# The clamp of an eigenvector recurrence off its dependent chain, and one QL sweep moved from the LSTM stage to the dense experts

## The chip, the core and the metric

The kernel runs on one core of a Trainium2 chip. The metric is the device time of one execution in microseconds, smaller is better. The core has a matrix engine (TensorE, PE in the rows; PEld is its weight load), a vector engine (VectorE, DVE), an activation engine (ScalarE, ACT), GpSimd (POOL) and SyncE (SP), which issues most DMAs. Each works through its own instructions in order, and they wait for one another on semaphores.

## The reference, cut to what matters

```python
x = x + L0_gnn(layernorm(x), adj, ...)   # two graph layers, then an LSTM over windows of 1, 2, 3, 4 nodes
x = x + L0_ffn(layernorm(x), ...)        # 32 small experts (128 -> 32 -> 128), one per token
x = x + L1_gnn(layernorm(x), adj, ...)   # graph layer in the eigenvector basis U
x = x + L1_ffn(layernorm(x), ...)        # 8 experts (128 -> 512 -> 128), two per token

def _L1_gnn_ref(features, A, W1, b1, W2, b2):
    deg = jnp.sum(A, axis=0) + jnp.sum(A, axis=1) - jnp.diagonal(A)
    d_inv_sqrt = jnp.where(deg > 0, jax.lax.rsqrt(deg), 0.0)
    L_norm = d_inv_sqrt[:, None] * (jnp.diag(deg) - A) * d_inv_sqrt[None, :]
    _, U = jnp.linalg.eigh(L_norm)
    agg = jnp.einsum('mn,bnd->bmd', U.T, features)
    ...
```

The activations are 128 graphs of 64 nodes with 128 features. The eigenvectors U of one 64x64 matrix are needed before the second graph layer can mix its tokens.

## The kernel before, in words

The activations stay in on-chip memory (X). Each engine has one program, and the eigenproblem is spread over the earlier stages as work for the vector engine:

- **First graph layers** (0 to about 250 us): the vector engine reduces the matrix to tridiagonal form while TensorE does the two graph layers (lines 788 to 834).
- **LSTM** (about 257 to 651 us): for window lengths p = 1 to 4, TensorE makes gates (lines 1662 and 1669), ScalarE applies the sigmoids and tanhs (1429, 1435), the vector engine forms cell and hidden state (992 to 1003). Two halves, u = 0 and 1, alternate. Before each of the vector engine's steps `beside_lstm` (line 970) lays some pieces of the eigenproblem: a piece is a few instructions of a QL sweep over leaves of 16 (`leaf_sweeps`, 688 to 786, 31 pieces to a sweep) and, as long as a pass lasts, one step of a Sturm count that brackets all 64 eigenvalues (`halves`, 868 to 911, 71 steps to a pass). How many pieces have been laid is kept proportional to the "room" of the steps passed. `BESIDE_LSTM = (5, 4, 4, 4)` says that there are four passes, with 5, 4, 4 and 4 sweeps.
- **Router of the first experts** (about 652 to 751 us), without eigenproblem work.
- **Dense experts** (about 752 to 1058 us): TensorE runs all 32 experts over the 16 tiles in four groups of four tiles (`experts`, 1715 to 1737), three in a hardware loop and the fourth after it. Beside the first three the vector engine does the last two passes, in hardware loops (`bisect_and_sweep`, 913). `BESIDE_FFN = ((1, 9), (1, 8))` gives a loop of one round with nine sweeps in its body and then another of one round with eight, so the code of the two stands one after the other.
- **Between the third and the fourth group** TensorE waits for a request of the vector engine (line 1742), multiplies the 64 eigenvalues out to a matrix for it (1743), and waits until that has been read (1744, `rows_read`; given at 1066), because the fourth group writes the same bank. Only then the fourth group starts.
- **Beside the fourth group** the vector engine computes the eigenvectors: a recurrence over the 64 rows from both ends (1110 to 1118), scans, normalisation and signs (1120 to 1187). After the fourth group TensorE serves two more requests (1750 to 1753) and the second graph layer begins (1785), then the routed experts to the end.

The recurrence's step, for three matrices and both ends at once (6 numbers in each of 64 partitions):

```python
ch(v.tensor_tensor(V6[:, :, :], ends(RR, i - 1), ends(NE3, i), ALU.mult))
ch(v.tensor_tensor(ends(QQ, i), ends(QQ, i), V6[:, :, :], ALU.add))
ch(v.reciprocal(V6[:, :, :], ends(QQ, i)))
ch(v.tensor_scalar(ends(RR, i), V6[:, :, :], 1e15, -1e15, ALU.min, ALU.max))
```

`ch` issues an instruction and makes the vector engine wait for its end. `ch.made` only counts it, and `ch.wait` waits for it later. GpSimd adds each finished tile of the dense experts to X (line 518) and before that splits the weights of the routed experts (509, 511).

Of the kernel before, what the change touches and what calls it, by code (L numbers as in the profile page):

```python
# [17 lines left out]
ALU = mybir.AluOpType  # L18
# [5 lines left out]
NODES = 64  # L24
# [26 lines left out]

SHIFTS = 24

BESIDE_LSTM = (5, 4, 4, 4)
SWEEP_PIECES = 31
BESIDE_FFN = ((1, 9), (1, 8))
LEAF = 16
BIG = 2.0 ** 100
HALF_EXPONENT = float(0x1fbd1df5)
# [25 lines left out]
def build(nc, xT, xrows, adj, adjT, wg, bg0, bg1, wihT, whhT, bih, bhh, rwT, rb, f0w1, f0b1, f0w2, f0b2,  # L85
          g1w, g1b1, g1b2, wgate, bgate, f1w1, f1w2, f1b, out):
    with ExitStack() as ctx:
        def sb(name, shape, dt=F32):
            return ctx.enter_context(nc.sbuf_tensor(name, shape, dt))
# [151 lines left out]
        REC = sb("REC", [P, SHIFTS])  # L241
        CNT = sb("CNT", [P, SHIFTS])
        ZZ = sb("ZZ", [NODES, 2, NODES])
        V6 = sb("V6", [NODES, 3, 2])
        AE = sb("AE", [NODES, 3])
        SC3 = sb("SC3", [NODES, 3, 3])
        lf = sb("lf", [NODES, 43, LEAF + 1])
# [299 lines left out]
        def _(dve):  # L547
            v = nc.vector
            ch = Chain(dve, eig_v)
# [363 lines left out]
            def bisect_and_sweep(passes, sweeps):  # L913
                with dve.Fori(0, passes):
                    st = Chain(dve, sturm_v)
                    lc = Chain(dve, leaf_v)
                    st.restart()
                    lc.restart()
                    counting = halves(st)

                    def sturm_step():
                        next(counting, None)

                    for _ in leaf_sweeps(lc, sweeps):
                        sturm_step()
                    for _ in counting:
                        pass
# [23 lines left out]
            def passes_beside_lstm():  # L951
                st = Chain(dve, sturm_v)
                lc = Chain(dve, leaf_v)
                for sweeps in BESIDE_LSTM:
                    counting = halves(st)
# [8 lines left out]
            def room(p, t):  # L964
                return 3 if t == 0 else 7 if p == 3 else 10
# [4 lines left out]
            def beside_lstm(p, t):  # L970
                rooms[0] += room(p, t)
                due = SWEEP_PIECES * sum(BESIDE_LSTM) * rooms[0] // all_room
                while laid[0] < due:
# [83 lines left out]

            for passes, sweeps in BESIDE_FFN:
                bisect_and_sweep(passes, sweeps)
# [15 lines left out]
            def three(k, per=1):  # L1075

                return SCRATCH[LOW, k * 3 * NODES:(k + per) * 3 * NODES].rearrange("p (m j) -> p m j", m=3)

            D3, E3, P3, NE3, QQ, RR = three(0), three(1), three(2), three(3, 2), three(5, 2), three(7, 2)
# [26 lines left out]
            def ends(t, i):  # L1106

                return t[:, :, i:2 * NODES - i:last - 2 * i]

            for i in range(NODES):  # L1110
                if i:
                    ch(v.tensor_tensor(V6[:, :, :], ends(RR, i - 1), ends(NE3, i), ALU.mult))
                    ch(v.tensor_tensor(ends(QQ, i), ends(QQ, i), V6[:, :, :], ALU.add))
                if i < NODES - 1:
                    ch(v.reciprocal(V6[:, :, :], ends(QQ, i)))
                    ch(v.tensor_scalar(ends(RR, i), V6[:, :, :], 1e15, -1e15, ALU.min, ALU.max))
                else:
                    ch(v.memset(ends(RR, i), 0.0))

# [785 lines left out]
```

## Time and profile before

| | us |
|---|---|
| median of 3 runs (lowest, highest) | 1587.33 (1586.61, 1589.1) |
| profiled execution, its own time | 1588.17 |
| its span, first to last instruction | 1586.4 |
| PE busy, DVE busy | 1286.2 (81%), 1210.5 (76%) |

How to read it: the profile is one execution. Its page cuts the span in 40 slices of 39.66 us and gives each engine's busy share in tenths. A row of the chain names the work that ended last, followed back from the end; a row of a timeline gives start, duration, engine, line and operation, in brackets how long the engine had been idle and what ended that. A matmul of the source stands as two or more records, because its operands are 32-bit.

### The profile page before, as it was taken

The page shows a single profiled execution, that of the slowest core. Times are in us where ns is not written, and L with a number is a line of the kernel's source. Part 1 is how long each engine was busy: PE and PEld are TensorE (multiplying, and loading weights), DVE is VectorE, ACT ScalarE, POOL GpSimd, SP SyncE. Part 2 cuts the span into 40 slices and gives each one's busy share as a digit, 9 for nine tenths or more (in the row PEclk, how much of TensorE's full clock was granted, in tenths as well). Part 3 has the DMA queues.
Part 4 walks back from the last instruction along what each step waited for, and adds up shares of the span by engine and source line. Part 5 has one row for each costly group of instructions (what it writes and reads, how often), then busy time and mean ns, then how long its engine had stood idle before and what let it go on. Part 6 is the DMA issues. An engine that isn't in the chain of part 4 may idle for free.

```text
span 1586.4 us, 20899 instructions
## 1 busy us (share of the span) xinstructions
PE 1286.2 (81%) x4822; PEld 802.8 (51%) x4822; DVE 1210.5 (76%) x6213; ACT 679.5 (43%) x1364; POOL 377.8 (24%) x401
## 2 busy tenths in 40 slices
PE   4767766888787878798999999998887179999970
PEld 3656653333454333576333333337776158878860
DVE  7888887988988789546999997855666248888864
ACT  2333324754454433222333333324334068888860
POOL 1000000000000011304400000000777626666660
PEclk8555556999999988888999999998888579999995
DMA  9339920000000000001300000000111257777749
GB/s 346 103 129 337 334 90 0 0 0 1 0 0 0 1 1 0 1 0 69 145 1 0 1 0 0 1 2 6 54 54 53 87 153 248 248 238 246 246 153 322
DMA packets 82506, 145.54 MB, mean 92 GB/s; under 512 B 17408, under 2 KB 57504, under 8 KB 81376
## 3 DMA queue, kind: packets, MB, share of 16 engines
q1 hardware_dynamic: 73312, 125.53, 24.4%
q0 software_dynamic: 9088, 18.89, 3.4%
q8 instruction: 30, 0.49, 0.1%
q14 instruction: 76, 0.62, 0.1%
HBM read 76.34 MB, written 67.99 MB: 91 GB/s over the span
## 4 chain that ended last, share of the span: by engine, by line
PE 60%; DVE 24%; POOL 5%; ACT 4%; issue 4%; DMA 2%; SPq 1%; ACTq 0%; POOLq 0%; DVEq 0%
PE PS L1732 8%; PE PS L1722 7%; PE PS L1669 6%; PE PS L1662 5%; PE PS L1825 4%; PE PS L1827 4%; PE PS L1826 4%; POOL slots L535 4%; PE PS L1724 3%; PE PS L1760 2%; PE PS L1605 2%; PE PS L1770 2%; PE PS L1701 1%; ACT SQ L1429 1%; PE PS L1546 1%
## 5 line engine op out<-in xcount | busy, mean ns | idle before, releaser
L1662 PE MATMUL PS<-Hh,WL 128*128 x504 | 213.3, 573 | 40.3 <-ACT CX L1429 20.6
L542 POOL DMA_INDIRECT shares_out<-NXT,SEND x156 | 159.7, 1024 | 116.2 <-DVE NXT L1335 78.3
L497 POOL TENSOR_TENSOR X<-X,Hh 128x512 f32<-128x512 f32 x16 | 26.1, 1665 | 631.6 <-DVE Hh L1003 631.6
L1662 PEld LDWEIGHTS PS<-Hh,WL 128*128 128x128 f32 x504 | 100.1, 202 | 147.9 <-issue 134.2
L1466 ACT ACTIVATE CX<-PS,B 128x512 f32<-128x512 f32 x128 | 87.3, 686 | 189.0 <-PE PS L1724 188.9
L1669 PE MATMUL PS<-NX,WL 128*128 128x512 f32 (+1 forms) x288 | 123.7, 576 | 29.0 <-DVE NX L1003 29.0
L535 POOL DMA_INDIRECT slots<-XROW,SLOT x128 | 123.1, 962 | 89.3 <-DVE SLOT L1252 47.0
L1732 PE MATMUL PS<-CX,W 128*128 128x512 f32 x256 | 141.9, 641 | 0.0
L1352 DVE TENSOR_TENSOR HIDL<-NX,HIDH 128x512 fp32r<-128x512 f32 x156 | 108.9, 698 | 42.6 <-ACT NX L1524 38.8
L1722 PE MATMUL PS<-Hh,W 128*128 (+1 forms) x256 | 133.2, 602 | 1.2 <-ACT WL L1447 0.9
L1523 ACT ACTIVATE HIDH<-PS,BT 128x512 fp32r<-128x512 f32 x156 | 107.7, 690 | 35.3 <-PE PS L1827 24.0
L1429 ACT ACTIVATE CX<-PS,BLS 128x512 f32<-128x512 f32 (+1 forms) x126 | 76.5, 635 | 96.3 <-PE PS L1669 62.7
L1429 ACT ACTIVATE SQ<-PS,BLS 128x512 f32<-128x512 f32 (+1 forms) x126 | 76.8, 640 | 69.1 <-PE PS L1669 60.1
L1524 ACT ACTIVATE NX<-PS,BT 128x512 f32<-128x512 f32 x156 | 106.3, 681 | 0.0
L1669 PEld LDWEIGHTS PS<-NX,WL 128*128 128x128 f32 x288 | 57.7, 204 | 90.8 <-issue 41.7
L1605 PE MATMUL PS<-QB,YQ 64*128 64x64 f32 (+42 forms) x128 | 38.8, 391 | 70.2 <-DVE QB L824 68.2
L1378 ACT ACTIVATE sc<-sc,eps_c 128x1 f32<-128x1 f32 (+1 forms) x63 | 18.6, 295 | 172.3 <-DVE sc L796 169.4
L518 POOL TENSOR_TENSOR X<-X,SQ 128x512 f32 x16 | 20.4, 1272 | 266.5 <-ACT SQ L1472 266.5
L1722 PEld LDWEIGHTS PS<-Hh,W 128*128 128x128 f32 x256 | 46.7, 190 | 63.8 <-issue 63.3
L1605 PEld LDWEIGHTS PS<-QB,YQ 64*128 64x128 f32 x128 | 30.3, 293 | 86.2 <-DVE QB L824 83.2
L1567 PE MATMUL PS<-MIX_A,SQ 128*128 128x128 f32 x256 | 63.7, 429 | 8.2 <-DVE SQ L584 7.6
L1825 PE MATMUL PS<-XH,W1T 128*128 128x512 f32 x156 | 65.9, 422 | 2.4 <-DVE XL L1313 1.4
(466 smaller groups left out, 3023.5 us busy)
## 6 DMA issues: line engine op xcount, KB each, us to landing
slots<-LG SPq DMA_DIRECT2D x30, 1188.0 KB, 15.1
W1T<-wsplit SPq DMA_DIRECT2D x39, 512.0 KB
W2T<-wsplit SPq DMA_DIRECT2D x39, 512.0 KB, 4.2
XR<-slots SPq DMA_DIRECT2D x39, 264.0 KB, 2.8
XROW<-shares_out SPq DMA_DIRECT2D x16, 512.0 KB, 7.8
X<-xT SPq DMA_DIRECT2D x4, 1024.0 KB, 10.3
W<-f1w SPq DMA_DIRECT2D x2, 2048.0 KB, 12.3
wsplit<-W1T SPq DMA_DIRECT2D x8, 512.0 KB, 2.7
```

Source lines behind the costliest of these rows:

```text
L535: g.indirect_dma_start(slots, bass.IndirectOffsetOnAxis(ap=SLOT[:, h, j:j + 1], axis=0), XROW[:, h * G1 + u, q, :], None).then_inc(S["f1", ...
L542: g.indirect_dma_start(shares_out, bass.IndirectOffsetOnAxis(ap=SEND[:, k % SENDS, q:q + 1], axis=0), BACK[:, k % 2, q * P:(q + 1) * P], N ...
L1352: v.tensor_tensor(HIDL[:, j % RING, :], NX[:, j % RING, :], HIDH[:, j % RING, :].bitcast(F32), ALU.subtract)\
L1429: last = a(GT[u][:, k, 0:cols], PS[:, 4 * u + k, 0:cols], ACT.Tanh if k == 2 else ACT.Sigmoid, bias=BLS[:, p - 1, k:k + 1])
L1523: a(HIDH[:, j % RING, :], PS[:, 1 + j % 3, :], ACT.Gelu, bias=BT[:, k % 4, c:c + 1])
L1524: a(NX[:, j % RING, :], PS[:, 1 + j % 3, :], ACT.Gelu, bias=BT[:, k % 4, c:c + 1]).then_inc(S["f1", "act"], 1)
L1605: mm(PS[:, 0, i:NODES], YQ[:, 0:1].broadcast_to([NODES, P]), QB[0:NODES, i:], start=True, stop=True)\
L1662: ins = mm(wide(PS[:, 4 * u + k, :], p), WIH[:, p - 1, k, :], window(p, i, u, t), start=True, stop=(t == 0))
L1669: mm(wide(PS[:, 4 * u + k, :], p), WHH[:, p - 1, k, :], wide(HS[:, u, :], p), start=False, stop=True).then_inc(L[p, "gate"], 1)
L1722: mm(PS[:, k % 4, :], W10[:, c, :], Hh[:, tok(g * GROUP + u)], start=True, stop=False)
L1732: mm(PS[:, 4 + u, :], W20[:, c, :], CX[:, j % 4, :], start=(c == 0), stop=False)\
L1825: mm(out, wh, xh, start=start, stop=False)
```

## The change

The LSTM stage gets 16 sweeps instead of 17 (the first pass has four instead of five), laid over the same steps. The dense experts get 18 instead of 17: one loop of two rounds with nine sweeps in its body takes the place of two loops of one round.

The recurrence's new step multiplies the unclamped reciprocal, clamped from above inside the same instruction, and stores the clamped one (RR), which is needed only after the recurrence, beside it. A second scratch tensor V7 keeps the product. Each step has four instructions as before, of which three wait for one another.

```diff
-    BESIDE_LSTM = (5, 4, 4, 4)
+    BESIDE_LSTM = (4, 4, 4, 4)
-    BESIDE_FFN = ((1, 9), (1, 8))
+    BESIDE_FFN = ((2, 9),)
...
-        V6 = sb("V6", [NODES, 3, 2])
+        V6, V7 = sb("V6", [NODES, 3, 2]), sb("V7", [NODES, 3, 2])
...
             for i in range(NODES):
                 if i:
-                    ch(v.tensor_tensor(V6[:, :, :], ends(RR, i - 1), ends(NE3, i), ALU.mult))
-                    ch(v.tensor_tensor(ends(QQ, i), ends(QQ, i), V6[:, :, :], ALU.add))
+                    term = ch.made(v.scalar_tensor_tensor(V7[:, :, :], V6[:, :, :], 1e15, ends(NE3, i), ALU.min, ALU.mult))
+                    v.tensor_scalar(ends(RR, i - 1), V6[:, :, :], 1e15, -1e15, ALU.min, ALU.max)
+                    ch.wait(term)
+                    ch(v.scalar_tensor_tensor(ends(QQ, i), V7[:, :, :], 1e30, ends(QQ, i), ALU.min, ALU.add))
                 if i < NODES - 1:
                     ch(v.reciprocal(V6[:, :, :], ends(QQ, i)))
-                    ch(v.tensor_scalar(ends(RR, i), V6[:, :, :], 1e15, -1e15, ALU.min, ALU.max))
                 else:
                     ch(v.memset(ends(RR, i), 0.0))
```

## Rows read from the trace of the kernel before

**Rows 1.** Stretches by stage: us, busy time of each engine, PEclk, DMA share, GB/s
```profile
256.50:651.00 394.50, 327.96 (x792) 157.86 (x792) 333.61 (x1880) 191.92 (x327) 14.23 (x8) 0.93 0.00 0
751.50:981.00 229.50, 229.03 (x504) 76.22 (x504) 209.72 (x1519) 77.52 (x120) 32.34 (x31) 1.00 0.07 28
981.00:1061.00 80.00, 77.69 (x177) 26.08 (x176) 62.96 (x351) 26.60 (x41) 6.83 (x11) 1.00 0.00 1
```
**Rows 2.** Timeline of PE between the third and the fourth group of experts
```profile
981.14 0.32 PE L1743 MATMUL PS<-ident,VC 64*64 64x64 f32 x2
981.83 1.12 PE L1722 MATMUL PS<-Hh,W 128*128 128x512 f32 x2 [0.36 <-DVEq L1066]
```
**Rows 3.** Timeline of DVE at the same place
```profile
975.72 0.14 DVE L1064 COPY VC<-sc 64x1 f32<-64x1 f32 x1
981.50 0.22 DVE L1065 TENSOR_SCALAR TMP<-PS 64x64 f32<-64x64 f32 x1 [5.64 <-PE PS L1743]
```
**Rows 4.** Timeline of DVE at the end of the eigenvectors
```profile
1055.06 0.25 DVE L1187 TENSOR_SCALAR ZZ<-SCRATCH,sc 64x64 f32<-64x64 f32 x1
1059.38 0.22 DVE L1188 COPY ZZ<-PS 64x64 f32<-64x64 f32 x1 [4.08 <-PE PS L1750]
```
**Rows 5.** Chain that ended last, LSTM stage: first and last vector piece of a sweep
```profile
266.22 0.08 DVE lf L700
...
650.96 0.17 DVE lf L770
```
**Rows 6.** Timeline of DVE beside the dense experts: sweeps start with L696
```profile
745.34 0.17 DVE L696 TENSOR_TENSOR lf<-lf 64x15 f32<-64x15 f32 x1 [0.41 <-DVE ONE L1019]
...
804.69 0.17 DVE L696 TENSOR_TENSOR lf<-lf 64x15 f32<-64x15 f32 x1
...
816.73 0.17 DVE L696 TENSOR_TENSOR lf<-lf 64x15 f32<-64x15 f32 x1
...
827.81 0.17 DVE L696 TENSOR_TENSOR lf<-lf 64x15 f32<-64x15 f32 x1
...
875.14 0.17 DVE L696 TENSOR_TENSOR lf<-lf 64x15 f32<-64x15 f32 x1 [0.45 <-DVE lf L786]
```
**Rows 7.** Timeline of POOL, the adds of finished tiles
```profile
814.84 1.31 POOL L518 TENSOR_TENSOR X<-X,SQ 128x512 f32 x1 [17.80 <-ACT SQ L1472]
...
982.02 1.27 POOL L518 TENSOR_TENSOR X<-X,SQ 128x512 f32 x1 [13.14 <-ACT SQ L1472]
```
**Rows 8.** Stretch of the first pass beside the dense experts, columns as in group 1
```profile
745.30:875.10 129.80, 128.92 (x303) 45.54 (x301) 121.86 (x804) 45.03 (x70) 31.97 (x32) 0.98 0.15 58
```
**Rows 9.** Page, DMA queues (packets, MB, share), and the issue of one 16 KB load
```profile
q8 instruction: 30, 0.49, 0.1%
...
ADJ<-adj SPq DMA_DIRECT2D x1, 16.0 KB, 2.1
```
**Rows 10.** Timeline of PE after an idle time, and the same matmuls later
```profile
653.72 5.70 PE L1678 MATMUL PS<-X,mean_w 128*128 128x512 f32 x8 [8.10 <-DVE Hh L1003]
...
672.33 3.68 PE L1678 MATMUL PS<-X,mean_w 128*128 x8
```
**Rows 11.** Stretch after that idle time, columns as in group 1
```profile
653.70:656.00 2.30, 2.28 (x3) 1.17 (x4) 0.07 (x1) 0.00 (x0) 2.26 (x2) 0.50 0.00 0
```
**Rows 12.** Timeline of DVE, one step of the recurrence and the next reciprocal
```profile
986.25 0.18 DVE L1115 RECIPROCAL V<-SCRATCH 64x6 f32<-64x6 f32 x1
...
986.66 0.16 DVE L1112 TENSOR_TENSOR V<-SCRATCH 64x6 f32<-64x6 f32 x1
986.86 0.16 DVE L1113 TENSOR_TENSOR SCRATCH<-SCRATCH,V 64x6 f32<-64x6 f32 x1
987.05 0.18 DVE L1115 RECIPROCAL V<-SCRATCH 64x6 f32<-64x6 f32 x1
```
**Rows 13.** Timeline of PE in the LSTM stage, two matmul groups after short idle times
```profile
385.47 3.70 PE L1669 MATMUL PS<-NX,WL 128*128 128x512 f32 x8 [2.30 <-DVE NX L1003]
...
547.12 5.40 PE L1669 MATMUL PS<-NX,WL 128*128 128x512 f32 x8 [2.15 <-DVE NX L1003]
```

## The prediction

> **What bounds the kernel now.** I read the page first, then the stretches by stage, then the timelines where stages meet, and last the chain inside the LSTM stage. The change touches two stages, and they have different limits.
>
> Beside the dense experts TensorE is the limit: it is busy 229.0 of the 229.5 us of the first three groups and 77.7 of the last stretch's 80.0, at a granted clock of 1.00 [rows 1]. The vector engine is nearly as full there (209.7 us). So the stage lasts as long as TensorE, as long as the vector engine keeps its two appointments. The first is between the third and the fourth group: the vector engine's request is written at 975.72 to 975.86, TensorE comes to it at 981.14, the answer is read at 981.50, and the vector engine has stood still for 5.64 us [rows 2, 3]. The second is at the end: the eigenvectors are ready at 1055.06 + 0.25, and the vector engine then waits 4.08 us for TensorE [rows 4]. Both are slack of the vector engine, and the smaller is what a later vector engine could lose unseen, but the appointments are not alike. Until the first is kept, TensorE may not start its fourth group, which begins only when line 1066 has answered [rows 2]. Time that the vector engine gains behind that point can't be used before it.
>
> In the LSTM stage (394.5 us) the vector engine is busy 333.6 us and TensorE 328.0 [rows 1]. The chain that ended last passes from one to the other. On it 511 pieces belong to instructions of QL sweeps; they add up to 61.9 us, the first and the last of them stand in [rows 5]. Seventeen sweeps are laid there, so one sweep has 61.9 / 17 = 3.6 us on the chain; the rest of it fills waits of the vector engine for ScalarE.
>
> **The change part by part.** (a) *One sweep less in the LSTM stage.* Its pieces are taken out evenly, 31 of 527. Taken from the chain as it stands this gives 3.6 us. If another path was just behind, less, down to 0. The most that one sweep can be worth is a sweep by itself, 827.81 - 816.73 = 11.1 us [rows 6]. I take 3.6, since the chain counts just the part that delayed something. The Sturm steps stay 71 to a pass, with four passes, and cost what they cost.
>
> (b) *One sweep more before the request.* The second round has nine sweeps instead of eight. The added one runs after its Sturm pass, by itself: 11.1 us, or 816.73 - 804.69 = 12.0 us where an add of GpSimd falls into it [rows 6, 7]. The add now seen at 982.02 [rows 7] belongs to the third group's last tile and falls into the added sweep, so I take 12.0, with 11.1 as the lower end.
>
> (c) *A loop of two rounds.* Before, the two passes stood one after the other and no jump back over them was ever taken; at the head of each, the vector engine stood 0.41 and 0.45 us [rows 6]. Now the second round jumps back over a body that had 804 busy instructions, waits not counted [rows 8]. No row of before shows such a jump. The lower end is 0, if it costs what these heads did. For the upper end: an instruction queue moved 30 packets with 0.49 MB, 16 KB each, and a load of 16 KB took 2.1 us from issue to landing [rows 9]; two such in series would be 4.2. I take one, 2.1 us, because the body is longer than what one such packet could hold if an instruction takes at least 21 bytes (16 KB / 804), and the nearest row to fetching code is a load of that size.
>
> The Trainium skill speaks against this edit ("Runtime: NRT & Kernel Launch", section "Instruction fetch mechanics"): a taken branch whose target is outside the two pages held makes the engine fetch that page by DMA before it goes on. By that rule the sum has the 2.1 us, and without it 2.1 us less; no run here shows it yet.
>
> (d) *What b and c do to TensorE.* The request comes 12.0 + 2.1 = 14.1 us later. Of the 5.64 us of slack, 0.36 is the matmul and its way (981.14 to 981.50) and some 0.05 the way of the request, which leaves 5.2. TensorE stands for 14.1 - 5.2 = 8.9 us; at the least 11.1 - 5.2 = 5.9, at the most 12.0 + 4.2 - 5.2 = 11.0. The fourth group and all behind it start that much later. ScalarE and GpSimd have nothing else to do meanwhile, and SP's next loads wait for the vector engine's tables long after.
>
> (e) *TensorE's clock after that wait.* An idle time of 8.10 us before the router stage was followed by matmuls at a granted clock of 0.50, the lower of its two levels (1.2 GHz), and eight matmuls took 5.70 us where the same eight took 3.68 later [rows 10, 11]. The fourth group begins with the same kind of matmul, 512 columns wide, so I add 2.0 us.
>
> (f) *The recurrence.* A step took 987.05 - 986.25 = 0.80 us, four instructions in a row, each waiting for the one before [rows 12]. With three in a row it should take 0.80 - 0.20 = 0.60, and 62 steps give back some 12 us. That lies wholly behind the request and beside the fourth group, which TensorE fills; it turns the 4.08 us of slack at the end into about 16. I cost it at nothing. If the cover were gone, the 12 us would count.
>
> **The sum**, against the profiled execution's own time (1588.17; its span is 1586.4, and the median of the runs shown is 1587.33, 0.84 lower): -3.6 (a) + 8.9 (b, c, d) + 2.0 (e) + 0 (f) = +7.3 us, 1595.5 on that execution and 1594.6 against the median.
>
> **The rivals.** *The LSTM stage gives back the whole sweep* (no change). Its vector engine is busy 85% of the stage, and a step that ends earlier can start everything later in it earlier. For it: pieces in front of lines 994 and 1003 do stand on the chain. Against it: 3.6 of a sweep is all that the chain holds. Price 11.1: +8.9 + 2.0 - 11.1 = -0.2, so 1587.1.
>
> *The LSTM stage also gets its clock back* (faster). Place: there TensorE falls to its lower level after short idle times. Eight matmuls took 5.40 us after 2.15 us of idleness and 3.70 after 2.30 us, 1.7 us apart [rows 13]. The slow one is one of eight groups of the stage that the timeline shows slowed in this way. Fewer pieces before line 1003 shorten those idle times. If all eight went: 1594.6 - 8 x 1.7 = 1581.0. Against it: 31 pieces over 144 steps shorten most idle times by nothing, and some of the eight follow 3.6 us of idleness. It decides from the seventh on (7.3 - 7 x 1.7 = -4.6).
>
> *The jump back is dear* (slower still): with 4.2 us, 1596.7; with nothing won in the LSTM stage besides, 1600.3.
>
> *The change's pass does less than it says*: if the request were not the gate because the fourth group could begin without it, b to e would be hidden and 3.6 us won, 1583.7. Against it stands the order in the code (1742 to 1745) and the 0.36 us that TensorE waited for line 1066 [rows 2]; I give it next to nothing, within the chance of faster.
>
> **How the numbers follow.** A measurement of this kernel can tell about 0.2%, 3.2 us, from no change. Forecast (slower by 3.2 to 10): 0.60. Jump dear or little won in the LSTM stage (slower by more): 0.13. Whole sweep back, or the low ends of b to e together (5.9 + 2.0 - 3.6 = +4.3, and less with a larger a): 0.20. Clock back, or no gate: 0.07. That makes slower 0.73, same 0.20, faster 0.07. The range takes in the whole sweep's 1587.1 below, and above reaches most of the way to 1600.3: 1586.8 to 1599.5. The likeliest case's own range is 1591 to 1598.
>
> **What would show it.** In the changed kernel's trace: the vector engine reads the eigenvalue matrix (line 1065 of before) with no wait of 5 us ahead of it, and TensorE has one of about 9 us before the fourth group, with a granted clock of 0.50 behind it. From the ninth sweep's last instruction of the first round to the first of the second there are some 2 us more than the 0.45 of before. The LSTM stage is 3 to 4 us shorter. A step of the recurrence takes 0.60 us, and the vector engine's wait at the end grows to about 16. I am wrong if TensorE enters the fourth group without a wait, or if the LSTM stage is shorter by more than 8 us.

## The result, and the profile after

| | us |
|---|---|
| before, median of 4 runs (lowest, highest) | 1586.97 (1583.75, 1589.1) |
| after, median of 4 runs (lowest, highest) | 1604.68 (1603.29, 1605.77) |
| ratio after / before, 95% interval | 1.0112 (1.0096 to 1.0128) |
| profiled execution after: its own time, its span | 1604.72, 1603.0 (before 1588.17, 1586.4) |

The kernel is slower by 17.7 us. The direction was forecast, the size was not: +7.3 us, with 1599.5 as the upper end. The time comes from two places. The stage of the dense experts lost what was forecast and a little more, and the LSTM stage, which was to give 3.6 us back, lost time too, together with the router behind it.

| stretch, from the two profiles (us) | before | after | forecast |
|---|---|---|---|
| LSTM: first matmul to last hidden state | 396.1 | 397.9 (+1.8) | -3.6 |
| router: its first matmul to the first sweep beside the dense experts | 91.6 | 95.5 (+3.9) | 0 |
| dense experts: that sweep to the answer at line 1065 | 236.2 | 247.4 (+11.2) | +8.9 |
| the answer to the copy of ZZ behind the fourth group | 77.9 | 79.6 (+1.7) | +2.0 |
| all the rest | 784.6 | 782.6 (-2.0) | 0 |

After's lines are one higher from 1114 on. First the page, its busy times and the TensorE clock by slices:

```profile
PE 1287.8 (80%) x4822; PEld 804.0 (50%) x4822; DVE 1202.6 (75%) x6213; ACT 680.1 (42%) x1364; POOL 378.1 (24%) x401
...
PEclk8555557999999988787999998998889579999995
```

TensorE is as busy as before (1286.2 us) in a span 16.6 us longer, and the vector engine less: the time went into waits. These are the vector engine's appointments, from its timeline, against [rows 3, 4, 6]:

```profile
750.55 0.17 DVE L696 TENSOR_TENSOR lf<-lf 64x15 f32<-64x15 f32 x1 [0.41 <-DVE ONE L1019]
...
883.86 0.17 DVE L696 TENSOR_TENSOR lf<-lf 64x15 f32<-64x15 f32 x1 [3.42 <-remote]
...
997.27 0.15 DVE L1064 COPY VC<-sc 64x1 f32<-64x1 f32 x1
...
997.98 0.22 DVE L1065 TENSOR_SCALAR TMP<-PS 64x64 f32<-64x64 f32 x1 [0.56 <-PE PS L1744]
...
1077.59 0.22 DVE L1189 COPY ZZ<-PS 64x64 f32<-64x64 f32 x1 [18.29 <-PE PS L1751]
```

The second round begins after 3.42 us of standing instead of 0.45. From there to the request it takes 997.27 - 883.86 = 113.4 us, where eight sweeps took 975.72 - 875.14 = 100.6. The wait at the answer is down from 5.64 us to 0.56, so here the vector engine is now the late one, and the wait at the end is up from 4.08 to 18.29. TensorE's timeline at the same place, against [rows 2]:

```profile
985.84 1.12 PE L1737 MATMUL PS<-RS,B 32*128 32x512 f32 x2
997.48 0.47 PE L1744 MATMUL PS<-ident,VC 64*64 64x64 f32 x2 [10.52 <-DVE VC L1064]
998.31 2.08 PE L1723 MATMUL PS<-Hh,W 128*128 128x512 f32 x2 [0.37 <-DVEq L1066]
```

TensorE stands for 10.52 us and comes out slow: the pair of matmuls takes 2.08 us instead of 1.12, and the granted clock is 0.50 from 998.3 to 1002 us, the lower of its two levels (1.2 GHz), and 1.00 from 1002 to 1006. One step of the recurrence, against [rows 12]:

```profile
1003.99 0.16 DVE L1112 SCALAR_TENSOR_TENSOR V<-V,SCRATCH 64x6 f32<-64x6 f32 x1
1004.07 0.15 DVE L1113 TENSOR_SCALAR SCRATCH<-V 64x6 f32<-64x6 f32 x1
1004.18 0.17 DVE L1115 SCALAR_TENSOR_TENSOR SCRATCH<-V,SCRATCH 64x6 f32<-64x6 f32 x1
1004.38 0.18 DVE L1117 RECIPROCAL V<-SCRATCH 64x6 f32<-64x6 f32 x1
1004.60 0.16 DVE L1112 SCALAR_TENSOR_TENSOR V<-V,SCRATCH 64x6 f32<-64x6 f32 x1
```

1004.60 - 1003.99 = 0.61 us, against 0.80; the clamped store of line 1113 runs beside the product.

Now the LSTM stage, where the forecast failed: the groups of the vector engine from 256.5 to 652 us (busy us, mean ns of one | idle time just before them and what ended it). Before:

```profile
L994 DVE TENSOR_TENSOR RS<-RS,SQ 128x512 f32<-128x512 f32 (+1 forms) x18 | 10.9, 608 | 26.8 <-ACT SQ L1429 26.8
L994 DVE TENSOR_TENSOR RS<-RS,CX 128x512 f32<-128x512 f32 (+1 forms) x18 | 10.7, 595 | 10.5 <-ACT CX L1429 10.3
```

After:

```profile
L994 DVE TENSOR_TENSOR RS<-RS,SQ 128x512 f32<-128x512 f32 (+1 forms) x18 | 11.0, 610 | 31.9 <-ACT SQ L1430 31.9
...
L994 DVE TENSOR_TENSOR RS<-RS,CX 128x512 f32<-128x512 f32 (+1 forms) x18 | 10.8, 601 | 16.5 <-ACT CX L1430 16.4
```

Ahead of line 994 the vector engine waited 26.8 + 10.5 = 37.3 us for ScalarE; now it waits 31.9 + 16.5 = 48.4. The difference, 11.1 us, is what one sweep takes by itself [rows 6]. Nearly all that was taken from the vector engine came back as waiting for another engine, and nothing of it as a shorter stage. Where a stage gets no shorter that can't be otherwise, so these rows say where the time went and not why; and the sum isn't steady (24.3 + 8.2 = 32.5 us in e1 below, with the LSTM code of before).

TensorE's side says more. Three stretches, with the columns of [rows 1]: the whole LSTM stage, in it the last round of window length p = 4 (a round takes one half of the graphs through the p steps), and the router. Before:

```profile
256.94:652.99 396.05, 327.96 (x792) 157.85 (x792) 335.02 (x1892) 191.76 (x327) 14.23 (x8) 0.93 0.00 0
586.52:652.99 66.47, 49.84 (x94) 20.50 (x93) 58.73 (x272) 24.52 (x37) 14.23 (x8) 0.83 0.00 0
653.72:745.34 91.62, 80.45 (x514) 67.37 (x515) 39.93 (x60) 18.22 (x32) 28.89 (x31) 0.84 0.03 12
```

After:

```profile
256.48:654.33 397.85, 325.55 (x792) 157.00 (x792) 325.23 (x1811) 192.03 (x327) 13.50 (x8) 0.92 0.00 0
581.39:654.33 72.94, 48.79 (x96) 20.12 (x94) 57.37 (x259) 24.52 (x37) 13.50 (x8) 0.81 0.00 0
655.06:750.55 95.49, 84.31 (x514) 69.65 (x515) 39.99 (x60) 18.22 (x32) 28.92 (x31) 0.80 0.03 11
```

TensorE's wait is the length of a stretch less its busy time. In the last round it grew by 7.5 us (16.6 to 24.1); in the stage ahead of that round it fell by 3.3 us (51.5 to 48.2). In the router it is 11.2 us in both: there TensorE worked 3.9 us longer on the same 514 matmuls, at a granted clock of 0.80 instead of 0.84.

### The profile page after: what moved, and what is told of

The parts are those of the page before. It is cut to its first block, busy times and chain, and to the rows that moved or that the text cites. A ratio compares the mean times of both kernels' runs of the same rounds, so it can differ in the third digit from the quotient of the medians.

```text
span 1603.0 us, 20898 instructions
## 1 busy us (share of the span) xinstructions
PE 1287.8 (80%) x4822; PEld 804.0 (50%) x4822; DVE 1202.6 (75%) x6213; ACT 680.1 (42%) x1364; POOL 378.1 (24%) x401
## 4 chain that ended last, share of the span: by engine, by line
PE 47%; DVE 36%; issue 5%; POOL 5%; ACT 4%; DMA 1%; SPq 1%; ACTq 0%; POOLq 0%; DVEq 0%
PE PS L1670 7%; PE PS L1663 7%; PE PS L1826 4%; PE PS L1828 4%; PE PS L1827 4%; POOL slots L535 4%; PE PS L1761 2%; PE PS L1733 2%; PE PS L1606 2%; PE PS L1723 2%; PE PS L1771 2%; DVE SCRATCH L752 2%; DVE REC L876 1%; PE PS L1679 1%; DVE SCRATCH L879 1%
## 5 line engine op out<-in xcount | busy, mean ns | idle before, releaser
L535 POOL DMA_INDIRECT slots<-XROW,SLOT x128 | 123.7, 967 | 87.7 <-DVE SLOT L1253 45.4
L1670 PEld LDWEIGHTS PS<-NX,WL 128*128 128x128 f32 x288 | 57.6, 204 | 93.4 <-DVE NX L1003 43.1
L1723 PEld LDWEIGHTS PS<-Hh,W 128*128 128x128 f32 x256 | 47.1, 191 | 64.1 <-issue 63.5
## 6 DMA issues: line engine op xcount, KB each, us to landing
X<-xT SPq DMA_DIRECT2D x4, 1024.0 KB, 10.5
```

The costliest lines, as they stand in the source:

```text
L535: g.indirect_dma_start(slots, bass.IndirectOffsetOnAxis(ap=SLOT[:, h, j:j + 1], axis=0), XROW[:, h * G1 + u, q, :], None).then_inc(S["f1", ...
L1670: mm(wide(PS[:, 4 * u + k, :], p), WHH[:, p - 1, k, :], wide(HS[:, u, :], p), start=False, stop=True).then_inc(L[p, "gate"], 1)
L1723: mm(PS[:, k % 4, :], W10[:, c, :], Hh[:, tok(g * GROUP + u)], start=True, stop=False)
```

## The experiments

The kernels stand as diffs against the changed kernel (e2 and f5 against the kernel before). Where an expectation gives theories letters, each is explained in it. Those with a 16-sweep LSTM stage from e4 on do the dense experts' eighteenth sweep late, behind the request, where it serves only the parity of the eigenvectors' signs and not the eigenvalues.

**First round: the change taken apart.** The recurrence alone:

```diff
-BESIDE_LSTM = (4, 4, 4, 4)
+BESIDE_LSTM = (5, 4, 4, 4)
-BESIDE_FFN = ((2, 9),)
+BESIDE_FFN = ((1, 9), (1, 8))
```

> Theory A (the loss has two places: the sweep moved ahead of TensorE's request costs some 13 us beside the dense experts, and the LSTM stage with 16 sweeps lies differently against GpSimd's residual adds and gets no shorter): with the recurrence alone changed, all sweeps where they were, nothing moves: 1587 us within 2, LSTM stage 394 to 397 us; the vector engine's wait before it copies the signs' matrix grows from 4.08 us to 15 or 16. Theory B (the second scratch tensor shifts the addresses of everything after it and that slows the small vector instructions or the stages ahead): 4 us or more slower, already in the LSTM stage.

Measured: 1587.78 us against 1586.84, ratio 0.9999 (0.9975 to 1.0023); the wait at the end is 16.79 us instead of 4.08. The faster recurrence only makes that wait longer, and the new code and the new scratch tensor cost nothing that these runs can tell. In its profile the LSTM stage takes 392.3 us and the router 94.3, against 396.1 and 91.6 before, although their code and pieces are those of before: so far apart can two single profiles lie there without a change.

The dense experts' sweep alone, with the old recurrence and 17 sweeps in the LSTM stage:

```diff
-BESIDE_FFN = ((1, 9), (1, 8))
+BESIDE_FFN = ((2, 9),)
```

> Only the loop beside the dense experts is changed (two rounds of nine sweeps; the LSTM stage keeps 17, so one sweep more is computed than before; old recurrence). Theory A: LSTM and router stages as before, the request 14 to 16 us later, TensorE waits 9 to 11 us for it and runs 1.7 to 2 us at the low clock, so 13 us slower, 1600. Theory C (all of the 17 us come from the dense experts, and the LSTM stage's difference is chance of one execution): 1603 to 1604.

Measured: 1605.37 us, ratio 1.012 (1.0073 to 1.0167), more than expected. In its profile (span 1598.4) it is 246.9 us to the answer and 80.9 behind it, 13.7 us more than before in the two together, and TensorE's wait is after's:

```profile
991.23 0.47 PE L1743 MATMUL PS<-ident,VC 64*64 64x64 f32 x2 [10.52 <-DVE VC L1064]
```

The profile is what theory A expected, the median what theory C did; four runs from 1600.22 to 1610.64 don't decide between them. Nor do they show that after, with one sweep less in all, is any faster than this kernel.

The jump back taken out of the changed kernel:

```diff
-BESIDE_FFN = ((2, 9),)
+BESIDE_FFN = ((1, 9), (1, 9))
```

> The changed kernel with its loop of two rounds written as two loops of one round with nine sweeps each, so that no jump back is taken. Theory A: the 3.42 us before the second round fall to 0.45, the wait before the fourth group shortens as much: 3.0 us faster than the changed kernel, 1601.7. If the engine has to fetch code there anyway, no difference.

Measured: 1603.59 us, ratio 1.0101 (1.0056 to 1.0145). The head of the second pass, and TensorE's wait at the request:

```profile
877.94 0.17 DVE L696 TENSOR_TENSOR lf<-lf 64x15 f32<-64x15 f32 x1 [0.45 <-DVE lf L786]
...
990.83 0.47 PE L1744 MATMUL PS<-ident,VC 64*64 64x64 f32 x2 [6.84 <-DVE VC L1064]
```

The head is at 0.45 us again, and TensorE waits 6.84 us instead of 10.52. In the profile the jump is worth 3.0 to 3.7 us; the two ratios don't resolve it.

The added sweep moved behind the request, one loop per pass as before:

```diff
-BESIDE_FFN = ((2, 9),)
+BESIDE_FFN = ((1, 9), (1, 8))
...
             v.nop().then_inc(rows_read, 1)
+            late = Chain(dve, leaf_v)
+            late.restart()
+            for _ in leaf_sweeps(late, 1):
+                pass
```

> LSTM stage with 16 sweeps as in the changed kernel, 17 sweeps ahead of the request as before, and the one sweep left done behind the request, beside the fourth group, in the time that the new recurrence gives back (12 us). Theory A: the dense experts cost what they did (236 us from the first sweep to the answer, no wait of TensorE over 0.5 us), so what is left is the LSTM and router stages: +2 to +6 us, 1589 to 1593. The prediction's own view (the LSTM stage gives 3.6 us, the changed kernel's longer stage is chance): 1583 to 1584.

Measured: 1591.4 us, ratio 1.0028 (1.0008 to 1.0047). The dense experts are as before (236.7 and 77.9 us), and both appointments have slack again:

```profile
988.18 0.21 DVE L1065 TENSOR_SCALAR TMP<-PS 64x64 f32<-64x64 f32 x1 [5.65 <-PE PS L1748]
...
1066.06 0.21 DVE L1193 COPY ZZ<-PS 64x64 f32<-64x64 f32 x1 [3.49 <-PE PS L1755]
```

So the gate is shown: the sweep and its jump cost 1.0112 / 1.0028, 0.84% or 13 us, ahead of the request, and the same sweep costs nothing behind it. But a kernel that does a sweep less in the LSTM stage and is otherwise covered should be faster than before, and it is 4.4 us slower. That loss lies in the LSTM stage and the router: from the first matmul of the one to the first sweep behind the other it is 488.4, 487.4 and 488.4 us in before, e1 and e2, with 17 sweeps, and 494.1, 491.7 and 494.2 in after, e3 and e4, with 16 laid anew.

**Second round: what in the LSTM stage.** In the profiles the last window length of the stage, p = 4, has two rounds. In the first the changed order gains (62.8 to 58.5 us), in the second it loses more (66.5 to 72.9); e1, with the order of before, has 60.5 and 66.8. In the second round GpSimd adds eight tiles to X (line 497), and beside it some vector instructions are slow. The first group of adds in the timeline of POOL, before and then after:

```profile
587.27 14.23 POOL L497 TENSOR_TENSOR X<-X,Hh 128x512 f32<-128x512 f32 x8 [579.32 <-DVE Hh L1003]
```

```profile
582.10 13.50 POOL L497 TENSOR_TENSOR X<-X,Hh 128x512 f32<-128x512 f32 x8 [574.14 <-DVE Hh L1003]
```

The vector engine beside after's adds, 582.1 to 595.6 us:

```profile
582.12 1.53 DVE L741 SCALAR_TENSOR_TENSOR lf<-lf 64x16 f32<-64x16 f32 x1
...
584.48 1.48 DVE L745 TENSOR_TENSOR lf<-lf 64x1 f32<-64x1 f32 x1
...
585.96 3.02 DVE L752 TENSOR_TENSOR SCRATCH<-SCRATCH 64x60 f32<-64x60 f32 x2
...
591.20 2.99 DVE L752 TENSOR_TENSOR SCRATCH<-SCRATCH 64x56 f32<-64x56 f32 x2
...
595.82 0.67 DVE L1003 TENSOR_TENSOR NX<-CX,RS 128x512 f32<-128x512 f32 x1
```

Line 745 takes 1.48 us, 0.15 elsewhere; line 741 takes 1.53, 0.22 elsewhere; the four instructions of line 752 take 1.5 each, 0.17 elsewhere. In after eight such instructions, one for each add, stand ahead of the step's line 1003, which TensorE needs. Before, three do:

```profile
593.61 0.62 DVE L1003 TENSOR_TENSOR NX<-CX,RS 128x512 f32<-128x512 f32 x1
...
594.27 1.34 DVE L740 TENSOR_TENSOR lf<-lf 64x1 f32<-64x1 f32 x1
595.53 1.56 DVE L741 SCALAR_TENSOR_TENSOR lf<-lf 64x16 f32<-64x16 f32 x1
```

The other five follow it, beside TensorE's matmuls. TensorE's wait for that step, before (5.35 us in e1) and then after:

```profile
594.27 6.40 PE L1669 MATMUL PS<-NX,WL 128*128 128x512 f32 x8 [3.64 <-DVE NX L1003]
```

```profile
596.54 6.72 PE L1670 MATMUL PS<-NX,WL 128*128 128x512 f32 x8 [10.17 <-DVE NX L1003]
```

Two kernels take the adds out of the stage, with 16 and with 17 sweeps, f1 from e4 and f2 from e1:

```diff
-                pool.wait_ge(L[SKIPS, "h"], 2 + 2 * SKIPS * (i // halves_of + 1))
+                pool.wait_ge(L[SKIPS, "h"], 2 + 2 * SKIPS * plan(SKIPS)[2])
```

> The 16-sweep kernel with the late sweep (the run before), and GpSimd's eight residual adds of the first half of the graphs put off until the LSTM stage is over, so that no add runs beside the vector engine there. Theory A (in the second round of window length 4 the adds each hold up one vector instruction, and with 16 sweeps these are all ahead of the first cell update, where TensorE has nothing left to do): the second round, last hidden state of the first round to last of the second, falls from 72.9 us to 58 to 60, as long as the first round (58.5). The router stage starts some 6 us later, behind four adds: 1584 to 1586 in all. Theory D (the pieces themselves lie worse there, adds or not): the second round stays 6 us longer than that of the next run, 66 us or more.

Measured: 1585.04 us, ratio 0.9995 (0.997 to 1.002).

> The kernel before with the new recurrence, 17 sweeps in the LSTM stage, the same eight adds put off. Theory A: the second round falls from 66.5 us to 61 to 63 (its first round takes 62.8), less than in the run above because there the adds fell beside TensorE's matmuls; with the adds ahead of the router 1587 to 1589. Theory D: no shorter than 65. By A the run above is 2 to 4 us faster than this one in the LSTM stage, what the prediction expected of one sweep less.

Measured: 1583.36 us, ratio 0.9983 (0.9963 to 1.0003). The second round falls to 59.4 us with 16 sweeps, as expected, and to 55.7 with 17, less than expected (f2's profile is of its longest execution, 1594.03 us), so the adds had cost 13.5 us there in the changed order and 10.8 to 11.1 in the old one. By the lengths that explains 2.7 us of the second round's 6.4, and 3.7 are still there without any add. By TensorE's waits it explains nearly all: without adds TensorE waits 14.0 us in that round with 16 sweeps and 13.0 with 17, with them 24.1 and 16.6 (18.0 in e1). Of the 3.7 us, 2.7 are TensorE at work: 45.4 us against 42.7, at a granted clock of 0.88 against 0.93. What the round gains is paid in part behind it: the router now begins 6.8 us after the last hidden state, behind the adds, instead of 0.7.

Two kernels spread the first eight adds, two to a step, f4 from e4 and f5 from before:

```diff
-                pool.wait_ge(L[SKIPS, "h"], 2 + 2 * SKIPS * (i // halves_of + 1))
                 for u in range(GROUP):
+                    pool.wait_ge(L[SKIPS, "h"], 2 + 2 * SKIPS * (i // halves_of + 1)
+                                 + (0 if i // halves_of else 2 * ((i * GROUP + u) // 2)))
```

> The 16-sweep kernel with the late sweep, and the eight adds spread in pairs over the four steps of the second round (each pair starts when a step's hidden states are out). Theory A: each pair holds up two instructions, and in most steps the vector engine has 1 to 3 us to spare before line 994, so the second round takes 60 to 65 us and nothing waits ahead of the router: 1580 to 1584, faster than the kernel before. Theory D: 1590 or more.

Measured: 1584.37 us, ratio 0.9993 (0.9977 to 1.0009), second round 63.4 us.

> The kernel before with nothing changed but the spread adds (17 sweeps, old recurrence, old loops). Theory A: the second round takes 62 to 66 us: 1583 to 1587, 2 to 4 us slower than the run above, which has one sweep less in the stage. If the spreading costs as much as it saves, 1587 as before.

Measured: 1582.92 us, ratio 0.9989 (0.9972 to 1.0006), second round 63.5 us. With the adds spread, the times of 16 and 17 sweeps can't be told apart. Neither can be told from before.

**Third round: the work itself, or where it lies.** The changed plan takes its 31 pieces out evenly and so moves every other piece. g1 leaves out the last sweep and keeps all pieces ahead of it where they were (e4, with these edits); g2 leaves nothing out and lays all 17 sweeps six pieces ahead (e1, with `+ 6` behind the same line):

```diff
-BESIDE_LSTM = (4, 4, 4, 4)
+BESIDE_LSTM = (5, 4, 4, 3)
...
-                due = SWEEP_PIECES * sum(BESIDE_LSTM) * rooms[0] // all_room
+                due = SWEEP_PIECES * 17 * rooms[0] // all_room
```

> The run with the late sweep, but the sweep that leaves the LSTM stage is the last of the fourth pass, and the pieces ahead of it are laid exactly as in the kernel before (at 17 sweeps' rate), so the adds and the four count reductions fall where they fell. Theory E (one sweep less is worth its pieces on the chain only if the rest stays where it was; laid out anew, long pieces and held-up instructions come to stand where TensorE waits): the first round of window length 4 as before (60.5 to 63 us), the second 63 to 64 instead of 66.5, since the last sweep's pieces hold 2.8 us of the chain: 1583 to 1585, some 7 us faster than the run with the late sweep. Theory F (16 sweeps cost more wherever they lie, for instance because the clock falls in longer idle times): 1589 or more.

Measured: 1586.21 us, ratio 0.9988 (0.9975 to 1.0002); LSTM 390.2 us, second round 62.9. The same work left out without moving the rest is 0.4% better than e4, and about even with before. The second round is as theory E expected, the time 1.2 us above its range. Against e1 TensorE's wait in that round is shorter by as much as the round, 3.9 us (14.1 against 18.0).

> The kernel before with the new recurrence and the same 17 sweeps in the LSTM stage, only laid six pieces ahead (one slot, some 2 us of vector work, moved from the end to the start). Theory E: the same work, but the stage's parts change by 3 us or more against 265 to 267 (up to the last hidden state of the first round's start), 60.5 to 63 and 66.5 us, in either direction, because the reductions and the adds meet other places. If only the amount of work counts: each part within 1.5 us of these.

Measured: 1592.59 us, ratio 1.0028 (1.0014 to 1.0042); LSTM 399.7 us. With no work taken out or added, a shift of six pieces costs as much as e4 does. Against e1 the part up to the first round of p = 4 and that round grew by 3.7 and 3.9 us, as far as expected (against before's profile by 2.0 and 1.6); the second round, with the adds, stayed (66.6 against 66.8). TensorE waits 71.5 us in the stage, against 69.3 in e1 and 68.1 before; it works 328.2, against 323.0 and 328.0.

The adds made few beside the stage: one to each of the first four steps of the round, the other twelve behind it, on g1 (g3) and on e1 (h1):

```diff
-                pool.wait_ge(L[SKIPS, "h"], 2 + 2 * SKIPS * (i // halves_of + 1))
                 for u in range(GROUP):
+                    pool.wait_ge(L[SKIPS, "h"], 2 + 2 * SKIPS + 2 * u if i == 0 else 2 + 2 * SKIPS * plan(SKIPS)[2])
```

> The first run of this set with GpSimd's adds rearranged: the four of the first group, which the router stage needs first, one at each step of the second round, the four of the second group after the LSTM stage. By A and E together: four instead of eight instructions held up, second round 58 to 61 us, router stage at once behind the last hidden state: 1577 to 1581, faster than the kernel before by 0.3 to 0.5%. If the adds behind the stage hold up the router: 1584 or more.

Measured: 1581.69 us, ratio 0.9951 (0.9933 to 0.9969), second round 55.4 us.

> All 17 sweeps in the LSTM stage and the new recurrence, as in the run with the recurrence alone (1583.8 us of span, not different from before), but GpSimd's first four residual adds one to a step and the other twelve behind the stage, as in the version that was faster than before (ratio 0.9951). If the gain of that version is the adds', this one is as fast: ratio about 0.995, the second round of window length 4 takes 56 to 60 us instead of 66.8. If it took the sweep that was left out as well, this one stays at 0.997 to 1.000, and the same round at 60 us or more. The wait of the vector engine at the end of the eigenvectors stays at 16 us or more, and the stage of the dense experts at 236.7 us to the answer.

Measured: 1580.5 us, ratio 0.9948 (0.993 to 0.9966), second round 57.6 us. Both beat both kernels, by the same amount, g3 0.7 us above the expected range and h1 as expected: the gain is the adds', and the sweep that g3 leaves out has no part in it that the times can tell. The adds in POOL's timeline of h1, and TensorE's wait for the first step:

```profile
584.56 1.53 POOL L497 TENSOR_TENSOR X<-X,Hh 128x512 f32<-128x512 f32 x1 [576.61 <-DVE Hh L1003]
590.86 1.56 POOL L497 TENSOR_TENSOR X<-X,Hh 128x512 f32<-128x512 f32 x1 [4.77 <-DVE NX L1003]
...
642.13 17.78 POOL L497 TENSOR_TENSOR X<-X,Hh 128x512 f32<-128x512 f32 x12 [14.99 <-DVE Hh L1003]
```

```profile
589.05 3.70 PE L1670 MATMUL PS<-NX,WL 128*128 128x512 f32 x8 [2.83 <-DVE NX L1003]
```

The twelve adds lie beside the router's first matmuls, and since the first tiles are done by then, the router begins 0.7 us after the last hidden state, as before. TensorE waits 2.83 us for the step at which after waits 10.17, and the eight matmuls behind it take 3.70 us instead of 6.72, as long as the faster group of [rows 13].

**The four pairs side by side**, each with 16 sweeps in the LSTM stage against 17 and the dense experts covered in all (e4, f4 and f1 lay them evenly, g3 leaves out the last):

| GpSimd's adds | 16 sweeps, ratio to before | 17 sweeps | p = 4, both rounds: 16, 17 (us) | TensorE's wait in the stage: 16, 17 | its busy time there: 16, 17 |
|---|---|---|---|---|---|
| as before | e4 1.0028 (1.0008 to 1.0047) | e1 0.9999 (0.9975 to 1.0023) | 129.8, 127.3 | 69.5, 69.3 | 328.4, 323.0 |
| spread | f4 0.9993 (0.9977 to 1.0009) | f5 0.9989 (0.9972 to 1.0006) | 120.3, 124.1 | 62.0, 69.0 | 326.5, 320.2 |
| all behind the stage | f1 0.9995 (0.997 to 1.002) | f2 0.9983 (0.9963 to 1.0003) | 117.9, 118.2 | 62.5, 65.7 | 323.1, 324.5 |
| few | g3 0.9951 (0.9933 to 0.9969) | h1 0.9948 (0.993 to 0.9966) | 118.2, 118.1 | 62.5, 68.0 | 322.5, 315.4 |

(f5 alone has the old recurrence, whose cost e1 can't tell from nothing.) In none of the pairs are 16 sweeps faster, but no pair alone can tell the forecast's 3.6 us (0.23%) from nothing. The profiles, one execution each, show where a gain may go. Wherever the adds are moved, and in g1, which keeps the rest in place (64.9 us against e1's 69.3), TensorE waits 3.2 to 7.0 us less with 16 sweeps; where the adds stay and the pieces move, it doesn't. In three of the four pairs TensorE works 5 to 7 us longer on the same matmuls with 16 sweeps, at a lower granted clock. Whether the missing sweep causes that isn't shown: with the same code in the stage, before and e1 are 5 us apart in busy time.

## Why the prediction was right in sign and wrong in size

**(b) The added sweep: right.** Forecast +12.0 us, measured 113.4 - 100.6 = 12.8.

**(c) The jump back: there, but mis-sized.** The term was 2.1 us; the head of the second round measured 3.42 - 0.45 = 3.0, and with the jump undone (e3) it is back at 0.45. In the two kernels with the jump the instruction queue q14 moved 78 packets, in all others 76 or 77; that fits a fetch of code and shows no more. The rule of the Trainium skill that the prediction weighed ("Runtime: NRT & Kernel Launch", section "Instruction fetch mechanics") agrees with the trace in sign; the price is the trace's.

**(d) What they do to TensorE: right.** The working gave 8.9 us with its sizes; with the measured ones it gives 12.8 + 3.0 - 5.2 = 10.6, and TensorE waited 10.52. Without the jump it gave 6.8, and e3 shows 6.84. The slack of 5.2 us and the gate at line 1066 are shown by e4 as well.

**(e) The clock after that wait: right, in after's own profile.** Forecast 2.0 us; the stretch behind the answer grew by 1.7 in after, and by 3.0 and 3.2 in e2 and e3.

**(f) The recurrence: right.** A step takes 0.61 us, the wait at the end is 18.29, and e1's ratio is 0.9999.

**(a) One sweep less in the LSTM stage: this is the step that failed.** It took 61.9 / 17 = 3.6 us from the chain "as it stands", with 0 as the worst. By the runs the time was lost instead: e4, which has this part with all else covered, is slower by 0.28%, 4.4 us. That is 8.0 of the 10.4 us between forecast and result; the other 2.4 are b to e (13.3 us by 1.0112 / 1.0028, forecast 10.9).

What was wrong is that the chain would stand. "Evenly" means that all other pieces move. Ahead of the last round of p = 4 TensorE waited 3.3 us less than before, about what the term gave. In that round it waited 7.5 us more, because the move put all eight instructions that GpSimd's adds hold up ahead of a step on which TensorE waited, instead of three; without the adds the difference is 0.9 (f1 and f2). The prediction reckoned with such an add beside the dense experts, in (b), and not with the eight in the LSTM stage. So the bound should have reached below nothing: g2 pays 0.28% for a shift alone. Whether a sweep taken out with the rest in place gives its 3.6 us stays open: g1 and g3 wait less, and their times don't show it.

**The router's 3.9 us** were no part of the forecast. They are TensorE's clock: the same matmuls took it 84.3 us instead of 80.5. Over the kernels run here that stage took from 90.6 us at a granted clock of 0.86 (h1) to 96.5 at 0.78 (f1), 90.6 to 95.1 with 17 sweeps and 92.9 to 96.5 with 16. Whether a part of it belongs to the change stays open, and with it how much of e4's 4.4 us is the LSTM stage's own: its profile is 1.9 us longer than before's there and 3.9 in the router.

**The rivals.** That the LSTM stage gives back the whole sweep, or its clock, didn't come about: e4 is slower, no pair shows a gain, and TensorE's work in the stage changed by 2.4 us, not by 8 x 1.7. The dear jump came nearest: its case with nothing won in the LSTM stage gave 1600.3. That the request is no gate is refuted by e4.

## What to carry to other kernels

A share of the critical chain says what taking work out can give only if the rest stays where it is. If the filling work is laid anew, look which pieces come to lie ahead of the other engine's waits, above all pieces that a third engine holds up, and let the range reach to the other side of nothing. Work ahead of a request costs its full length once the slack is spent, and the same work behind it costs nothing where it is covered. Where two engines disturb each other, as GpSimd's adds and the vector engine do here, moving the disturbance away from the critical steps was worth more (0.5%) than anything that the change tried. And before a stage's length is read as waiting, look at the busy time: here the clock moved single stages by 4 to 5 us.

## What the runs showed of the hardware

Each add of GpSimd (1.5 us) held up one small vector instruction with two inputs, from 0.15 to 0.23 us to 1.3 to 1.6; reciprocals between them, with one input, kept their 0.28. The Trainium skill has this as an exclusive lock ("SBUF — State Buffer", section "SBUF: two separate sides": the engine that comes second waits for the other's whole instruction), and the trace agrees: the delayed instruction lasts as long as the add. Eight adds lengthened a round by 10.8 to 13.5 us, and making them four shortened it by 9.2 (66.8 us in e1, 57.6 in h1). Little of the 9.2 us is waiting: TensorE waited 16.6 us instead of 18.0 and worked 41.0 instead of 48.8, at a granted clock of 0.98 instead of 0.83. In g3 against g1 4.4 of 7.5 us are TensorE at work. So in these profiles the held-up steps cost mostly by the clock behind the waits. In after's added sweep an add held up an instruction with one tensor input as well (line 724, 1.27 us instead of 0.22), so two inputs are not the only case.

A loop of two rounds on the vector engine, with 804 busy instructions in its body, stood 3.42 us before its second round (3.21 in e2); as two loops it stood 0.45.
